# K and Q projections as float32r high and low products, with whole-matrix loads of the weights

**Profile.** One profiled execution on the slowest core, in us unless ns is written; L12 is line 12 of the kernel. 1 busy time (PEld: TensorE's weight loads), 2 busy tenths in 40 slices (PEclk: granted clock), 3 DMA queues, 4 the chain that ended last, 5 costly groups with the idle time before them and its releaser, 6 DMA issues.

```text
span 110.0 us, 1397 instructions; the slowest of 8 cores (108.5 to 110.0 us)
## 1 busy us (share of the span) xinstructions
PE 103.1 (94%) x520; PEld 86.0 (78%) x520; DVE 70.0 (64%) x120; ACT 45.6 (41%) x88; POOL 3.5 (3%) x14
## 2 busy tenths in 40 slices
PE   5967999999999998999999999999999999999960
PEld 2337999988886475969898899889998899888730
DVE  0570076249732179788999999898989947331250
ACT  4036063376241003267937391928346633222200
POOL 3230000000000010100000000000000000000000
PEclk9999988888888888888888888888888888888888
DMA  3999999989999999999996300000000000000014
GB/s 86 153 218 326 358 325 261 250 215 247 286 300 276 336 384 358 287 320 349 367 359 264 146 16 0 0 6 0 0 0 0 0 0 6 0 0 0 0 33 134
DMA packets 7446, 18.32 MB, mean 167 GB/s; under 512 B 752, under 2 KB 2256, under 8 KB 7312
## 3 DMA queue, kind: packets, MB, share of 16 engines
q1 hardware_dynamic: 7440, 18.24, 54.2%
HBM read 17.78 MB, written 0.46 MB: 166 GB/s over the span
## 4 chain that ended last, share of the span: by engine, by line
PE 88%; DMA 7%; SPq 1%; DVE 1%; issue 0%; ACT 0%
PE ps L799 23%; PE ps L773 14%; PE ps L765 7%; PE ps L839 7%; DMA wk<-in_w_qkv 7%; PE ps L829 6%; PE ps L708 6%; PE ps L728 6%; PE ps L694 4%; PE ps L746 4%; PE ps L791 3%; PE ps L675 2%; PE ps L754 2%; PE ps L782 2%; PE ps L737 1%; SPq L259 1%
## 5 line engine op out<-in xcount | busy, mean ns | idle before, releaser
L799 PE MATMUL ps<-w_hi,hidT 128*112 128x512 f32 x64 | 25.0, 434 | 0.0
L373 ACT ACTIVATE w_hi<-w_real 128x1024 fp32r<-128x1024 f32 (+1 forms) x16 | 14.3, 897 | 8.8 <-DVE w_real L551 8.6
L558 DVE TENSOR_TENSOR w_lo<-w_real,w_hi 128x1024 fp32r<-128x1024 f32 (+1 forms) x16 | 16.3, 1023 | 2.2 <-ACT w_hi L373 2.1
L773 PE MATMUL ps<-z_split,w_hi 128*128 128x224 f32 x80 | 16.3, 302 | 0.0
L773 PEld LDWEIGHTS ps<-z_split,w_hi 128*128 128x128 f32 x80 | 15.1, 223 | 1.0
L799 PEld LDWEIGHTS ps<-w_hi,hidT 128*112 128x112 f32 x64 | 13.0, 202 | 3.0
L799 PE MATMUL ps<-w_lo,hidT 128*112 128x512 f32 x32 | 13.9, 434 | 0.0
L382 ACT ACTIVATE hidT<-ps,cols_sb 128x224 fp32r<-128x224 f32 x16 | 7.1, 441 | 15.2 <-PE ps L782 15.2
L773 PE MATMUL ps<-z_split,w_lo 128*128 128x224 f32 x40 | 12.2, 305 | 0.0
L541 DVE SCALAR_TENSOR_TENSOR w_real<-q_raw,scale_up_sb 128x512 f32<-128x512 int32 x16 | 10.9, 687 | 0.0
L564 DVE TENSOR_TENSOR hidT<-hid_raw,hidT 128x224 fp32r<-128x224 f32 x16 | 6.2, 390 | 7.1 <-ACT hid_raw L383 7.0
(11 more groups left out here) (84 smaller groups left out, 131.8 us busy)
## 6 DMA issues: line engine op xcount, KB each, us to landing
q_raw<-in_q_up_down SPq DMA_DIRECT2D x7, 1024.0 KB, 22.0
k_raw<-in_ctx_k SPq DMA_DIRECT2D x2, 528.0 KB, 11.7
wk<-in_w_qkv SPq DMA_DIRECT2D x4, 256.0 KB, 7.5
wq<-in_w_qkv SPq DMA_DIRECT2D x2, 512.0 KB, 9.3
wv_raw<-in_w_qkv SPq DMA_DIRECT2D x2, 512.0 KB, 11.4
v<-in_ctx_v SPq DMA_DIRECT2D x2, 512.0 KB, 11.8
q_raw<-in_q_up_down SPq DMA_DIRECT2D x2, 512.0 KB, 14.1
lora_raw<-in_lora SPq DMA_DIRECT2D x1, 1024.0 KB, 19.5
```

The costliest lines, as they stand in the source:

```text
L373: act.activation(w_part(0, n, part), w_real(n)[:, part, :], ACT.Copy).then_inc(w_hi, 1)
L558: dve.tensor_tensor(w_part(1, n, part), w_real(n)[:, part, :], raw(w_part(0, n, part)), ALU.subtract).then_inc(w_lo, 1)
L773: pe.matmul(ps[:, HID[n % HID_SLOTS], 0:T], w_part(a, n, 0)[:, k * P:(k + 1) * P], z_split[b][:, k, :], start=(k == 0 and (a, b) == PASSES ...
L799: mm = pe.matmul(ps[0:S, ACC[b], :], hidT[a][:, n % HID_SLOTS, rows_of(b)], w_part(c, n, 1), start=(n == 0 and (a, c) == PASSES[0]), stop= ...
```

**Starting point.**

| what | us |
|---|---|
| median of 3 runs (lowest to highest) | 111.62 (111.36 to 111.96) |
| the profiled execution's own time | 111.75 |
| its span on the slowest core (all cores) | 110.0 (108.5 to 110.0) |
| busy on that core: TensorE / VectorE / ScalarE | 103.1 / 70.0 / 45.6 |
| mean granted TensorE clock, core by core | 0.83 to 0.836 |

**Computes.**

```python
def reference(x, ctx_2048, mask, Wq, bq, Wk, bk, Wv, bv, w_up_q, w_up_scale, b_up, up_a, up_b,
              w_down_q, w_down_scale, b_down, down_a, down_b):        # argument names shortened
    def xattn(x, attention_mask, k_cache, v_cache, Wq, bq, Wk, bk, Wv, bv):
        Q = jnp.einsum('bqe,fe->bqf', x, Wq) + bq
        K_new = jnp.einsum('bqe,fe->bqf', x, Wk) + bk
        V_new = jnp.einsum('bqe,fe->bqf', x, Wv) + bv
        past_kv_len = attention_mask.shape[-1] - x.shape[1]            # 375 - 112
        K = jax.lax.dynamic_update_slice(k_cache, K_new, (0, past_kv_len, 0))
        V = jax.lax.dynamic_update_slice(v_cache, V_new, (0, past_kv_len, 0))
        scores = jnp.einsum('bqe,bke->bqk', Q, K) / jnp.sqrt(512.) + attention_mask
        return jnp.einsum('bqk,bke->bqe', jax.nn.softmax(scores, axis=-1), V)

    def ffn(x1):
        def dequant4bit(q, scale):
            return (q.astype(jnp.float32) - 7.5) * jnp.repeat(scale, 64, axis=1)
        y1 = x1 @ dequant4bit(w_up_q, w_up_scale).T + b_up + x1 @ up_a @ up_b
        x2 = jax.nn.relu(y1)
        return x2 @ dequant4bit(w_down_q, w_down_scale).T + b_down + x2 @ down_a @ down_b

    x = x + xattn(layernorm(x), mask, ctx_2048, ctx_2048, Wq, bq, Wk, bk, Wv, bv)
    return x + ffn(layernorm(x))
```

**Patch.** The K and Q products are made of float32r halves, three products each instead of one in float32. ScalarE makes the high halves of x (from PSUM, one batch row at a time) and of the K and Q weights (one of 4 tiles at a time), VectorE the low halves; the scale of Q moves from x to its weights. Each of the three projection matrices is loaded by one transfer with 8 KB per partition, and the context values with 4 KB per partition, which interleaves their keys; the transposes of the probabilities step accordingly. x is normalised and transposed a whole batch row at a time, two more matmuls of zeros stand around these transposes, and the high halves lie where later feed-forward weights are loaded, so that two more of those loads wait for K and Q.

```diff
-WARM = (12, 1, 1, 6, 0, 2)
+WARM = (12, 2, 2, 6, 0, 2)
...
-        xT = m.sb("xT", [P, KT, T], F32)
+        xT = [m.sb(f"xT{h}", [P, KT, T], F32R) for h in range(2)]
...
+        pairs_at = m.at + 3 * 4 * KT * E
+        def projection(name, pair):
+            raw_tile, low = m.shared((f"{name}_raw", f"{name}_lo"), [P, KT, E], (F32, F32R))
+            return raw_tile, [Map(pairs_at + pair * pair_bytes).sb(f"{name}_hi", [P, KT, E], F32R), low]
+        wk_raw, wk = projection("wk", 3)
+        wq_raw, wq = projection("wq", 7)
+        wv_raw, wv = projection("wv", 6)
...
-        X_T, AV, Z_T = ((0, 6), (1, 7)), ((0, 2), (1, 3)), ((2, 0), (3, 1))
+        X_T, AV, Z_T = (0, 1), ((0, 2), (1, 3)), ((2, 0), (3, 1))
...
-            def load_halves(stage, i, sems):
-                for h in range(2):
-                    part = slice(h * 2 * E, (h + 1) * 2 * E)
-                    sp.dma_start(flat(stage[:, 2 * h:2 * h + 2, :]), w_qkv[i, :, part]).then_inc(sems[h], 16)
+            def load_weights(stage, i, done):
+                sp.dma_start(flat(stage[:]), w_qkv[i]).then_inc(done, 16)
...
-                             ctx_v[b, P - S:VROWS, :].rearrange("(t p) e -> p t e", p=P)).then_inc(s_vctx[b], 16)
+                             ctx_v[b, P - S:VROWS, :].rearrange("(p t) e -> p t e", t=VT - 1)).then_inc(s_vctx[b], 16)
...
             def load_q(i):
-                if i == 4:
+                if i == 3:
+                    sp.wait_ge(kproj, KT)
+                elif i == 4:
                     sp.wait_ge(scored, NB)
                 elif i == 6:
                     sp.wait_ge(vproj, NB)
+                elif i == 7:
+                    sp.wait_ge(qproj, KT)
...
-            for k in range(KT):
-                sp.dma_start(wk[:, k, :], w_qkv[0, :, k * E:(k + 1) * E]).then_inc(s_wk[k], 16)
-            load_halves(wq, 1, s_wq)
+            load_weights(wk_raw, 0, s_wk)
+            load_weights(wq_raw, 1, s_wq)
...
-            load_halves(wv_raw, 2, s_wv)
+            load_weights(wv_raw, 2, s_wv)
...
+            def x_high(b):
+                act.wait_ge(xt_t, b + 1)
+                act.activation(xT[0][:, :, rows_of(b)],
+                               ps[:, X_T[b], 0:KT * S].rearrange("p (k s) -> p k s", k=KT), ACT.Copy).then_inc(x_hi, 1)
+            def w_high(k, loaded, stage, split, scale, done):
+                if k == 0:
+                    act.wait_ge(loaded, 16)
+                act.activation(split[0][:, k, :], stage[:, k, :], ACT.Copy, scale=scale).then_inc(done, 1)
...
-            xt_copy(0, 0)
-            xt_copy(0, 1)
-            xt_copy(1, 0)
-            act.wait_ge(xt_copied, 3)
-            act.wait_ge(x1_copied, 1)
-            act.activation(flat(x_scaled[:]), flat(xT[:]), ACT.Copy, scale=SCALE).then_inc(x_scale_done, 1)
-            act.activation(flat(x_split[0][:]), flat(xT[:]), ACT.Copy).then_inc(x_hi, 1)
+            x_high(0)
+            x_high(1)
+            for k in range(KT):
+                w_high(k, s_wk, wk_raw, wk, 1.0, wk_hi)
+            for k in range(KT):
+                w_high(k, s_wq, wq_raw, wq, SCALE, wq_hi)
...
+            def x_low(b):
+                dve.wait_ge(x_hi, b + 1)
+                dve.tensor_tensor(xT[1][:, :, rows_of(b)],
+                                  ps[:, X_T[b], 0:KT * S].rearrange("p (k s) -> p k s", k=KT),
+                                  raw(xT[0][:, :, rows_of(b)]), ALU.subtract).then_inc(x_lo, 1)
...
-                for half in range(2):
-                    ln_apply(b, x_norm[0:S, b, cols_of(half)], x_in[0:S, b, cols_of(half)])
-            dve.wait_ge(xt_t, 2 * NB)
-            dve.tensor_copy(xT[:, k_of(1), rows_of(1)],
-                            ps[:, X_T[1][1], 0:KT // 2 * S].rearrange("p (k s) -> p k s", k=KT // 2)).then_inc(x1_copied, 1)
+                ln_apply(b, x_norm[0:S, b, :], x_in[0:S, b, :])
+            for b in range(NB):
+                x_low(b)
+            for k in range(KT):
+                dve.wait_ge(wk_hi, k + 1)
+                dve.tensor_tensor(wk[1][:, k, :], wk_raw[:, k, :], raw(wk[0][:, k, :]), ALU.subtract).then_inc(wk_lo, 1)
+            for k in range(KT):
+                dve.wait_ge(wq_hi, k + 1)
+                dve.scalar_tensor_tensor(wq[1][:, k, :], wq_raw[:, k, :], SCALE, raw(wq[0][:, k, :]),
+                                         ALU.mult, ALU.subtract).then_inc(wq_lo, 1)
...
-            dve.wait_ge(x_hi, 1)
-            dve.tensor_tensor(flat(x_split[1][:]), flat(xT[:]), raw(flat(x_split[0][:])), ALU.subtract).then_inc(x_lo, 1)
...
+            def x_transpose(b):
+                pe.wait_ge(norm, b + 1)
+                for k in range(KT):
+                    last = pe.transpose(ps[:, X_T[b], k * S:(k + 1) * S], x_norm[0:S, b, k * P:(k + 1) * P],
+                                        ident[0:S, 0:S])
                 last.then_inc(xt_t, 1)
+            def project(banks, w, high, low, done):
+                for k in range(KT):
+                    order = [(i, j, f) for i, j in PASSES for f in range(KT)]
+                    if k == KT - 1:
+                        order = [(i, j, f) for f in range(KT) for i, j in PASSES]
+                    pe.wait_ge(high, k + 1)
+                    for i, j, f in order:
+                        if (i, j, f) == (1, 0, 0):
+                            pe.wait_ge(low, k + 1)
+                        elif (i, j, f) == (0, 1, 0):
+                            pe.wait_ge(x_lo, NB)
+                        mm = pe.matmul(ps[:, banks[f], 0:T], w[i][:, k, f * P:(f + 1) * P], xT[j][:, k, :],
+                                       start=(k == 0 and (i, j) == PASSES[0]),
+                                       stop=(k == KT - 1 and (i, j) == PASSES[-1]))
+                        if k == KT - 1 and (i, j) == PASSES[-1]:
+                            mm.then_inc(done, 1)
...
+                    keys = slice(0, P) if t == 0 else slice(P + t - 1, VT * P, VT - 1)
+                    last = pe.transpose(ps[:, P_T[b], t * S:(t + 1) * S], probs[0:S, b, keys], ident[0:S, 0:S])
...
-            pe.wait_ge(xt_copied, 3)
-            for k in range(KT):
-                if k == KT // 2:
-                    pe.wait_ge(x1_copied, 1)
-                pe.wait_ge(s_wk[k], 16)
-                for f in range(KT):
-                    mm = pe.matmul(ps[:, K_NEW[f], 0:T], wk[:, k, f * P:(f + 1) * P], xT[:, k, :],
-                                   start=(k == 0), stop=(k == KT - 1))
...
-            for half in range(2):
-                if half == 0:
-                    pe.wait_ge(x_scale_done, 1)
-                pe.wait_ge(s_wq[half], 16)
-                for f in range(KT):
-                    for k in (2 * half, 2 * half + 1):
-                        mm = pe.matmul(ps[:, Q[f], 0:T], wq[:, k, f * P:(f + 1) * P], x_scaled[:, k, :],
-                                       start=(k == 0), stop=(k == KT - 1))
...
+            pe.wait_ge(x_hi, NB)
+            project(K_NEW, wk, wk_hi, wk_lo, kproj)
+            project(Q, wq, wq_hi, wq_lo, qproj)
```

More of the change, by code:

```diff
@@ L120, in build @@
         lora_b_up = m.sb("lora_b_up", [P, H], F32R)
-        over_hid = Map(m.at)
         hid_raw = m.sb("hid_raw", [P, HID_SLOTS, T], F32)
         hidT = [m.sb(f"hidT{h}", [P, HID_SLOTS, T], F32R) for h in range(2)]
-        x_scaled = over_hid.sb("x_scaled", [P, KT, T], F32)
-        x_split = [over_hid.sb(f"x_split{h}", [P, KT, T], F32R) for h in range(2)]
         scale_down_sb = m.sb("scale_down_sb", [P, E], F32)
@@ L129, in build @@
         w_at = m.at
-        wk, wq = (m.sb(name, [P, KT, E], F32) for name in ("wk", "wq"))
-        wv_raw, wv_low_tile = m.shared(("wv_raw", "wv_lo"), [P, KT, E], (F32, F32R))
         pair_bytes = 4 * 4 * E
-        late = m.at + 4 * pair_bytes
-        kT = [Map(late).sb("kT0", [P, NB, KT, KPAD], F32R), k_low_tile]
-        wv = [Map(late + 2 * pair_bytes).sb("wv_hi", [P, KT, E], F32R), wv_low_tile]
+        pairs_at = m.at + 3 * 4 * KT * E
[5 more added lines that the diff above has]
+        wv_raw, wv = projection("wv", 6)
+        kT = [Map(pairs_at + 4 * pair_bytes).sb("kT0", [P, NB, KT, KPAD], F32R), k_low_tile]
+        assert m.at == pairs_at
         pairs = [m.shared((f"q_raw{i}", f"w_real{i}", f"w_lo{i}"), [P, 2, 2, E], (I32, F32, F32R)) for i in range(NP)]
@@ L166, in build @@
         s_x = [sem(f"s_x{b}") for b in range(NB)]
-        s_wk = [sem(f"s_wk{k}") for k in range(KT)]
-        s_wq = [sem(f"s_wq{i}") for i in range(2)]
-        s_wv = [sem(f"s_wv{i}") for i in range(2)]
+        s_wk, s_wq, s_wv = sem("s_wk"), sem("s_wq"), sem("s_wv")
         s_cols, s_rows = sem("s_cols"), [sem(f"s_rows{i}") for i in range(2)]
@@ L184, in build @@
             sem("u_done"), sem("up_done"), sem("vl_done"), sem("down_done"), sem("acc_done"))
-        xt_copied, k_copied, q_copied, exp_done, p_copied, z_copied = (
-            sem("xt_copied"), sem("k_copied"), sem("q_copied"), sem("exp_done"), sem("p_copied"), sem("z_copied"))
```

(50 more changed lines are left out.)

**Outcome.** Faster: a run takes 7.3% less time than it did.

The kernel became 7% faster: 103.4 us (median of 4 runs, 102.99 to 111.04) beside 111.58 us, a ratio of 0.927 with a 95% interval of 0.923 to 0.931. The ratio leaves out the run of 111.04 us, in which one pair of cores had a mean clock of 0.84. 110.9 us had been predicted, with a range from 109.7 to 112.3.

What follows compares the result with a forecast made beforehand. TensorE was taken to set the end nearly throughout: K and Q products save 1.97 us, K's later start adds 1.2 us, net -0.75 us, giving 110.9 us, range 109.7 to 112.3.

Steps and rivals of the forecast that it cites:

- an earlier end of Q: K and Q on TensorE: 1.97 us saved against K starting 1.2 us later, net -0.75 us.
- the sum: Whole kernel: -1.97 us for K and Q products, +1.2 us for the later K start, net -0.75 us.
- TensorE sets the end, so that what K and Q save comes off the end and the later stages shift along: From 8.9 us through K, Q and scores: TensorE runs without a gap, so savings shorten and K's delay lengthens the kernel.
- Saved: 1.97 us, by float32r at 119 to 132 ns an instruction: K and Q products: 48 float32r instructions each; K 5.73 us, 0.94 less; Q 6.32 us, 1.03 less.
- Added: K starts at 10.3 us instead of 9.06, since the whole matrix has to land first: Before K: wk lands at 9.5 us, then 0.63 us on ScalarE and 0.15 us handover; +1.2 us.
- The early rate of the loads rises with larger pieces: Early wk and wq loads: about 350 GB/s from 5.5 us, where slices with 2 KB pieces moved 153 and 218.

**Why the prediction was wrong.**

The direction was right by luck and the size far off: 0.7 us of gain were forecast, 8.2 us were measured, and the path that was forecast, an earlier end of Q, gave no gain: on the slowest core Q ended 1.1 us later. The main cause of the measured outcome was in no term of the sum: the change keeps TensorE's full clock. Before, the clock fell to 0.81 on all cores at 13 to 14 us, in the midst of the float32 products of K, and stayed there to the end; after, it is 1.00 from 16 us on. On the slowest core what follows Q takes 77.7 us instead of 86.9 us. That the float32 format of these products is the cause is shown by three kernels, on chips where before takes 111.8 to 111.9 us: with the loads of the change alone, K and Q still in float32, 113.9 us; with the products of the change alone, 102.65 us, in the traced run at a mean clock of 0.99 to 1.00; with the rest of the products' change kept and K and Q turned back into float32 instructions, 112.3 us at 0.83 to 0.84. The format changes how often the clock falls and is no switch: on these chips 56 of 68 pairs of cores fell with float32, and none of 48 with float32r on one of them, but one of 16 did in the four runs of after first compared with before.

Point by point:

- *TensorE sets the end, so that what K and Q save comes off the end and the later stages shift along.* This step failed. The later stages did not shift, they ran at another clock, and shrank from 86.9 to 77.7 us. The page of before shows it: the row of the clock falls from 9 to 8 in the sixth slice, within K, and never rises again. The prediction took the slower pace of Q (230 ns against 208 ns for K) as given and never asked what had ended the full clock, or whether the change would take that away.
- *Saved: 1.97 us, by float32r at 119 to 132 ns an instruction.* The mechanism was right and the size 0.6 us too high. At equal, full clock K and Q take 12.34 us in float32 (a core that kept the clock, in the kernel with the loads of the change alone) and 10.95 us in float32r, 114 ns an instruction: 1.4 us.
- *Added: K starts at 10.3 us instead of 9.06, since the whole matrix has to land first.* Right in kind. The matrix landed at 9.3 to 10.8 us on those cores of after where K waited for it, 9.5 had been taken, and ScalarE's 0.64 us followed. K starts at 9.8 to 11.6 us over the eight cores, on five of them within 0.3 us of the 10.3 that was forecast; but the slowest core sets the time, and there it starts at 11.57 us, 2.5 us later than before.
- *Nothing was forecast for the idle gap ahead of K.* On the slowest core TensorE stood idle for 3.2 us there. Five of eight cores then ran at 0.50, 1.2 GHz, for some 3.5 us, and their K and Q took 12.58 us instead of 10.95: 1.6 us that no term held. With the gap filled by 8 matmuls of zeros, the stretches at 0.50 were gone and the kernel took 101.4 to 101.7 us, beside 102.7 to 104.6 us of after on the same chip.
- *The early rate of the loads rises with larger pieces.* In part. The third slice moved 299 GB/s instead of 218 (318 in a run with the loads of the change alone), but the next two 274 and 289, where before had 326 and 358, and about 350 had been taken. K's first piece now is four times as large, so the start became later all the same.

By work alone there was less to gain than forecast, if anything. On a chip where before has a mean clock of 0.96 to 0.98 and takes 103.0 us, the products alone won 1.0 us and the loads alone lost 2.9 us; after itself was not run there.

Not all of the clock came through. If TensorE set all of the 86.9 us behind Q, at 0.81 / 1.00 they would be an estimated 70.4 us; they are 77.7 us. The chain that ended last is TensorE's for 71% of the span instead of 88%; between 37 and 52 us it now runs through VectorE, ScalarE and GpSimd.

**What to carry to other kernels.**

Read the clock row of the page before summing durations: where it falls and stays down, ask which instructions ran just before, because a change to those can move every later stage. A format that saves little time by itself (1.4 us here) can decide the clock of the next 80 us. And compare both kernels on the same chip: the kernel before and the one with the products of the change alone are 9% apart on one chip and 1% on another.

**What was not expected of the hardware.**

The third clock level. Beside the stretches at 0.50, every fall in the traces during K and Q went to 0.81, between the levels 1.2 and 2.4 GHz. The Trainium skill's page "TensorE: Matmul & The Clock Gate", Part 1, "Seeing it yourself", names a peak-current limiter that takes a whole die to 13/16 of the clock, 1.95 GHz, while three or more of its cores run dense matmuls, and says it depends on the data. The level agrees (0.81). The grain does not: in one execution cores 6 and 7 had a mean clock of 0.84 and cores 4 and 5, of the same die, 0.98 and 1.00; in all traces both cores of a pair went to 0.81 and came back within some 0.3 us of each other. The same part of the Trainium skill's page advises to budget 1.95 GHz for sustained dense matmuls on all cores. The kernel before bears that out, the one with the products of the change alone does not: there all eight cores ran at 0.99 to 1.00, TensorE busy for 91% of the span. That current is the quantity that differs between float32 and float32r was not measured.

The chips differ. Parts of the change were run on three. On two of them a fall during K or Q lasts to the end, more than 90 us; on the third both formats fall, with the loads of before float32 at 14 to 16 us and float32r at 17 to 19 us, and the clock returns by 35 us while TensorE is as busy as before. Float32r thus does not exempt a kernel; it kept the clock on one chip and lost it for a while on another. Why the feed-forward block's own float32 products, 32 instructions in four bursts of 1.5 us between 54 and 62 us, do not bring the clock down in the kernel after was not tried.
